# Fill tiles aligned to query blocks on two alternating banks, and a normalization in two halves

### Which function is being tuned?

```python
def _L0_attn_ref(x, Wq, bq, Wk, bk, Wv, bv, Wo, bo):
    q, k, v = heads(x @ Wq.T + bq), heads(x @ Wk.T + bk), heads(x @ Wv.T + bv)
    q = q * cos + rotate_half(q) * sin
    k = k * cos + rotate_half(k) * sin
    attn = softmax(einsum('bhqd,bhkd->bhqk', q, k) * D ** -0.5)
    out = einsum('bhqk,bhkd->bhqd', attn, v)
    return out.transpose(0, 2, 1, 3).reshape(B, S, E) @ Wo.T + bo

def _L0_ffn_ref(inputs, ln_w, ln_b, W1, b1, W2, b2):
    x = residual = bf16_round(inputs)
    h = mx_layernorm(x, ln_w, ln_b)
    h = mx_gelu(mx_linear(h, W1, b1))      # mx_linear(x, W, b): quantized x @ quantized W.T + b
    return bf16_round(residual + mx_linear(h, W2, b2))

xn = _layernorm(x)                         # x is 4 x 4096 x 2048
return x + _L0_attn_ref(xn, ...) + _L0_ffn_ref(xn, ...)
```

### What does the change do?

Fill tile `f` is now made entirely in block 17 + `f`: two fills in step 0, one in each of steps 1 to 14, none in step 15. Fill tiles and transposes share banks 6 and 7: in a block the fill tile has one of them and the transposes of the block before have the other, and they swap with every block. VectorE takes the fill tile right after the normalization of its block, and the transposes wait for this. The multiply of the normalization is split in two, one instruction for each bank of `av_sums`, each with its own signal; the next block's first value products are ordered by bank and wait for each half apart. The transposes move from step 2 to step 3.

```diff
-FILL0 = 17
-FILLS = [3, 2, 1, 1, 1, 1, 1, 1, 0, 0, 0, 0, 1, 1, 1, 2]
+FILL0 = 64 - NF
+FILLS = [2] + [1] * 14 + [0]
...
-        left = [(16 * (FILL0 + f) + i, FILLS[i]) for i in range(12, 16)]
-        left += [(16 * (FILL0 + f + 1) + i, FILLS[i]) for i in range(8)]
         kt = 0
-        for gv, n in left:
-            steps[gv] = [(f, kt + x) for x in range(n)]
+        for i, n in enumerate(FILLS):
+            steps[16 * (FILL0 + f) + i] = [(f, kt + x) for x in range(n)]
             kt += n
...
-    at_sums = psum[:, 6, :].bitcast(BF16)[:, 0:512]
+    def at_sums(gq):
+        return psum[:, 6 + gq % 2, :].bitcast(BF16)[:, 0:512]
+    def fill_bank(f):
+        return bk(6 + (FILL0 + f) % 2)
...
             def back(gq):
-                t.wait_ge(sem("v_an"), gq + 1)
-                if gq >= 1:
-                    t.wait_ge(sem("v_av"), gq)
+                t.wait_ge(sem("v_an"), 2 * gq + 2)
+                if gq >= FILL0:
+                    t.wait_ge(sem("v_fe"), gq - FILL0 + 1)
+                if gq >= 2:
+                    t.wait_ge(sem("v_av"), gq - 1)
...
                             if f == 0:
                                 t.wait_ge(sem("xla_ld"), 256)
-                            else:
-                                t.wait_ge(sem("v_fe"), f)
+                            t.wait_ge(sem("v_av"), FILL0 + f - 1)
...
-                    if i == 0 and gq >= 1:
-                        t.wait_ge(sem("v_an"), gq)
                     t.wait_ge(sem("s_p"), gv + 1)
-                    for k in range(2):
-                        kc = 2 * i + k
-                        for j in range(4):
+                    for half in range(2):
+                        if i == 0 and gq >= 1:
+                            t.wait_ge(sem("v_an"), 2 * gq - 1 + half)
+                        for k in range(2):
+                            kc = 2 * i + k
+                            for j in (2 * half, 2 * half + 1):
...
-                    if i == 2 and gq >= 1:
+                    if i == 3 and gq >= 1:
                         back(gq - 1)
...
-                rb = bass.AP(r4.tensor, r4.offset, [r4.ap[0], [2, 2], [1, 2], [0, D]])
-                v.tensor_tensor(an[:, s].rearrange("p (b j) d -> p b j d", b=2), av_sums[:, :, :, 0:D], rb,
-                                ALU.mult).then_inc(sem("v_an"), 1)
+                for b in range(2):
+                    rb = bass.AP(r4.tensor, r4.offset + 2 * b, [r4.ap[0], [1, 2], [0, D]])
+                    v.tensor_tensor(an[:, s, 2 * b:2 * b + 2, :], av_sums[:, b, :, 0:D], rb,
+                                    ALU.mult).then_inc(sem("v_an"), 1)
...
-                if 0 <= gq - FILL0 - 1 < NF:
-                    take_fill(gq - FILL0 - 1)
                 for m, part in PARTS[gq]:
                     prep(m, part)
                 normalize(gq)
+                if gq >= FILL0:
+                    take_fill(gq - FILL0)
```

More of the change, by code:

```diff
@@ L107 @@
 NF = 46
-FILL0 = 17
-FILLS = [3, 2, 1, 1, 1, 1, 1, 1, 0, 0, 0, 0, 1, 1, 1, 2]
+FILL0 = 64 - NF
+FILLS = [2] + [1] * 14 + [0]
 def fill_steps():
-    steps, done = {}, 0
+    steps = {}
     for f in range(NF):
-        left = [(16 * (FILL0 + f) + i, FILLS[i]) for i in range(12, 16)]
-        left += [(16 * (FILL0 + f + 1) + i, FILLS[i]) for i in range(8)]
         kt = 0
-        for gv, n in left:
-            steps[gv] = [(f, kt + x) for x in range(n)]
+        for i, n in enumerate(FILLS):
+            steps[16 * (FILL0 + f) + i] = [(f, kt + x) for x in range(n)]
             kt += n
@@ L569, in load_w1f, with store_h1 @@
                 sy.dma_start(w1f[f % 2][:].rearrange("p a b -> p (a b)"), w1q[f]).then_inc(sem(f"wf_ld{f % 2}"), 16)
+            def store_h1(f):
+                sy.wait_ge(sem("v_fe"), f + 1)
+                sy.dma_start(h1_h[f], h1s[:]).then_inc(sem("h1_st"), 16)
             load_p(0)
@@ L586, in _ @@
                     load_w1f(gq - FILL0 + 1)
-                if 0 <= gq - FILL0 - 1 < NF:
-                    f = gq - FILL0 - 1
-                    sy.wait_ge(sem("v_fe"), f + 1)
-                    sy.dma_start(h1_h[f], h1s[:]).then_inc(sem("h1_st"), 16)
+                if gq > FILL0:
+                    store_h1(gq - FILL0 - 1)
                 for m, part in PARTS[gq]:
@@ L598, in _ @@
             assert c == QB
+            store_h1(NF - 1)
             def load_xlt(tb):
@@ L732, in back @@
             def back(gq):
-                t.wait_ge(sem("v_an"), gq + 1)
-                if gq >= 1:
-                    t.wait_ge(sem("v_av"), gq)
+                t.wait_ge(sem("v_an"), 2 * gq + 2)
[3 more added lines that the diff above has]
+                    t.wait_ge(sem("v_av"), gq - 1)
                 for j in range(4):
-                    mm = t.transpose(at_sums[:, j * 128:(j + 1) * 128], an[:, gq % 2, j, :], ident[:])
+                    mm = t.transpose(at_sums(gq)[:, j * 128:(j + 1) * 128], an[:, gq % 2, j, :], ident[:])
                 mm.then_inc(sem("t_at"), 1)
@@ L761, in _ @@
                                 t.wait_ge(sem("xla_ld"), 256)
-                            else:
-                                t.wait_ge(sem("v_fe"), f)
+                            t.wait_ge(sem("v_av"), FILL0 + f - 1)
                             t.wait_ge(sem(f"wf_ld{f % 2}"), 16 * (f // 2 + 1))
-                        mm = t.matmul(bk(7), w1f[f % 2][:, :, kt], xla[:, kt, :], start=(kt == 0), stop=(kt == 15))
+                        mm = t.matmul(fill_bank(f), w1f[f % 2][:, :, kt], xla[:, kt, :], start=(kt == 0), stop=(kt == 15))
                         if kt == 15:
@@ L769, in _ @@
                         t.wait_ge(sem(f"v_ld{h % 2}"), 16 * (h // 2 + 1))
-                    if i == 0 and gq >= 1:
-                        t.wait_ge(sem("v_an"), gq)
                     t.wait_ge(sem("s_p"), gv + 1)
-                    for k in range(2):
-                        kc = 2 * i + k
-                        for j in range(4):
[L777 to L780, removed]
+                    for half in range(2):
[4 more added lines that the diff above has]
+                            for j in (2 * half, 2 * half + 1):
+                                mm = t.matmul(av_sums[:, half, j % 2, 0:D + 1],
+                                              pt[:, gv % 6, k * 512 + j * 128:k * 512 + (j + 1) * 128],
+                                              vhs[h % 2][:, kc, 0:D + 1],
+                                              start=(kc == 0 and j % 2 == 0), stop=(kc == 31 and j % 2 == 1))
                     mm.then_inc(sem("t_p"), 1)
-                    if i == 2 and gq >= 1:
+                    if i == 3 and gq >= 1:
                         back(gq - 1)
@@ L812, in _ @@
                         elif n < 6:
-                            t.wait_ge(sem("v_an"), 64)
+                            t.wait_ge(sem("v_an"), 128)
                         if wu == 0:
@@ L1271, in keep @@
                 v.wait_ge(sem("t_at"), gq + 1)
-                v.tensor_copy(av[:, h, qb * 512:(qb + 1) * 512], at_sums).then_inc(sem("v_av"), 1)
+                v.tensor_copy(av[:, h, qb * 512:(qb + 1) * 512], at_sums(gq)).then_inc(sem("v_av"), 1)
             def take_fill(f):
@@ L1280, in take_fill @@
                     v.wait_ge(sem("h1_st"), 16 * f)
-                v.tensor_scalar(h1s[:], bk(7), b1_s[:, f:f + 1], None, ALU.add).then_inc(sem("v_fe"), 1)
+                v.tensor_scalar(h1s[:], fill_bank(f), b1_s[:, f:f + 1], None, ALU.add).then_inc(sem("v_fe"), 1)
             for gq in range(64):
```

### What does the profiler show before the change?

One profiled execution on the slowest core, in us unless ns is written; L12 is line 12 of the kernel. 1 busy time (PEld: TensorE's weight loads), 2 busy tenths in 40 slices (PEclk: granted clock), 3 DMA queues, 4 the chain that ended last, 5 costly groups with the idle time before them and its releaser, 6 DMA issues.

```text
span 4647.8 us, 70764 instructions; the slowest of 8 cores (4618.6 to 4647.8 us)
## 1 busy us (share of the span) xinstructions
PE 4188.1 (90%) x25293; PEld 2527.6 (54%) x25792; DVE 2453.2 (53%) x3470; ACT 1735.2 (37%) x1854; POOL 416.9 (9%) x523
## 2 busy tenths in 40 slices
PE   3796899699897889999999979799999999999998
PEld 2343434344343566666666634366666666666665
DVE  3365778668767777777777636654004400440040
ACT  2413211221112899999999910131023003300300
POOL 1031333103120000000000000000100010001010
PEclk8898999899998999999999989899999999999998
DMA  9545344564666446454544488856655664556554
GB/s 221 179 100 153 101 105 120 138 177 107 166 148 192 153 143 186 169 175 157 184 156 176 135 225 240 232 158 200 195 169 151 198 209 149 172 176 196 163 190 138
DMA packets 259985, 778.69 MB, mean 168 GB/s; under 512 B 64720, under 2 KB 125728, under 8 KB 214336
## 3 DMA queue, kind: packets, MB, share of 16 engines
q1 hardware_dynamic: 166128, 580.71, 39.2%
q0 software_dynamic: 31504, 117.66, 12.1%
q10 hardware_dynamic: 62016, 75.77, 4.8%
HBM read 641.97 MB, written 174.06 MB: 176 GB/s over the span
## 4 chain that ended last, share of the span: by engine, by line
PE 65%; DVE 13%; DMA 10%; issue 5%; SPq 3%; ACT 2%; ACTq 1%; POOL 1%; DVEq 0%; POOLq 0%
PE psum L870 18%; PE psum L854 14%; PE psum L777 9%; PE psum L751 8%; PE psum L725 8%; PE psum L722 3%; PE psum L765 3%; DMA qin<-w1h 2%; DMA acc_h<-acs_d 2%; SPq L609 2%; DVE qin L1107 2%; DVE qam L1092 2%; DMA xb_a<-xs 2%; DMA xn_h<-xnb 1%; DVE t L1165 1%
## 5 line engine op out<-in xcount | busy, mean ns | idle before, releaser
L970 ACT ACTIVATE pt<-psum,cneg 128x1024 bf16<-128x1024 f32 x1024 | 1087.4, 1113 | 139.3 <-PE psum L751 136.0
L870 PE MATMUL psum<-g,w2t 128*128 128x512 bf16 x4015 | 891.9, 382 | 21.6 <-DMA w2t<-w2q 14.7
L870 PEld LDWEIGHTS psum<-g,w2t 128*128 128x128 bf16 x4096 | 588.9, 144 | 324.2 <-issue 22.3
L854 PE MATMUL psum<-xlt_b,w1t 128*128 128x512 bf16 x2006 | 440.5, 379 | 2.2
L1016 ACT ACTIVATE g<-psum,b_s 128x512 bf16<-128x512 f32 x210 | 144.0, 687 | 633.5 <-PE psum L854 485.2
L854 PEld LDWEIGHTS psum<-xlt_b,w1t 128*128 128x128 bf16 x2048 | 295.2, 144 | 146.8
L777 PEld LDWEIGHTS psum<-vh_a,pt 128*128 128x128 bf16 x4096 | 277.0, 98 | 172.2 <-issue 73.4
L777 PE MATMUL psum<-vh_a,pt 128*128 128x129 bf16 x4096 | 321.4, 222 | 53.2 <-DVE an L1265 52.8
L1032 ACT ACTIVATE h<-psum,b_s 128x512 bf16<-128x512 f32 x64 | 44.0, 687 | 864.8 <-PE psum L870 864.8
L896 ACT ACTIVATE sq<-stage 128x512 bf16<-128x512 bf16 x192 | 120.9, 630 | 653.1 <-POOL stage L398 653.1
L725 PE MATMUL psum<-xnt,w_a 128*128 128x512 bf16 x1503 | 346.5, 389 | 2.6 <-issue 1.2
(11 more groups left out here) (145 smaller groups left out, 4594.3 us busy)
## 6 DMA issues: line engine op xcount, KB each, us to landing
w2t<-w2q SPq DMA_DIRECT2D x128, 1024.0 KB, 6.0
w1t<-w1q SPq DMA_DIRECT2D x210, 512.0 KB, 3.6
qin<-w1h SPq DMA_DIRECT2D x64, 1024.0 KB, 9.2
qin<-w2h SPq DMA_DIRECT2D x50, 1024.0 KB, 7.1
w1q<-qout SPq DMA_DIRECT2D x64, 512.0 KB
w2q<-qout SPq DMA_DIRECT2D x24, 1024.0 KB
v_h<-stage ACTq DMA_DIRECT2D x32, 520.0 KB, 7.9
k_t<-stage ACTq DMA_DIRECT2D x32, 512.0 KB, 3.0
```

The source lines that it names most:

```text
L854: mm = t.matmul(bk(RING[n % 8]), w1t[:, c6 % 6, :, kt], xlt[tb % 2][:, kt, :], start=(kt == 0), stop=(kt == KT - 1))
L870: mm = t.matmul(bk(RING[n % 8]), w2t[:, m % 4, :, k], gsl[GSLOT[(tb, a)]][:, k, :], start=(a == 0 and k == 0), stop=(a == 1 and k == 31))
L970: sc.activation(pt[:, gp % 6, :], psum[:, 2 * (gp % 2):2 * (gp % 2) + 2, :].rearrange("p a b -> p (a b)"), AF.Exp, bias=cneg[:, h:h + 1], ...
```

### What were the times without the change?

| what | before |
|---|---|
| median of 3 runs | 5027.22 us (4655.06 to 5170.69) |
| the profiled execution's own time | 4649.36 us |
| its span | 4647.8 us, the slowest of 8 cores (4618.6 to 4647.8 us) |
| TensorE busy | 4188.1 us, 90% |
| VectorE busy | 2453.2 us, 53% |
| ScalarE busy | 1735.2 us, 37% |
| exponentials, L970, x1024 | 1087.4 us busy, 1113 ns each, 139.3 us idle before them |
| attention, first to last exponential | 1458.8 to 2683.3 us |

### What was expected?

TensorE was taken to set the pace where fills are woven into attention. Savings of 14 us over 46 fill blocks and perhaps 3 us in 17 others led from 4649 us to a forecast of 4634 us, range 4600 to 5130.

### What happened to the run time?

The kernel now needs 0.56% more time.

| what | before | after |
|---|---|---|
| ratio to before, 95% interval | | 1.0056 (1.0034 to 1.0077): slower by 0.56% |
| fastest run | 4638.44 us (42 runs) | 4666.32 us (40 runs) |
| median of all runs | 4961.04 us | 4710.59 us |
| the profiled execution's own time | 4649.36 us | 4677.7 us |
| span of its slowest core | 4647.8 us (core 0) | 4676.1 us (core 4) |

A forecast was written before the change was run, and what follows sets the result against it.

The forecast's parts named there:

- the earlier need for the weights: Fill blocks: each fill weight is wanted earlier; if TensorE waited 2.1 us a block for it, about 4745 us.
- a slow-down over 2%: Whole kernel against like runs: slower by over 2%, chance 0.04; within 2% had 0.92.
- VectorE's copy of the fill tile: Between normalization and the next block's work: if it made TensorE wait 2.1 us a block, about 4745 us.
- TensorE sets the pace where fills are woven in: Attention with fill tiles: TensorE busy 96.44 of 100 us at full clock, ScalarE 90.74.
- Fills cost 0.21 us each and 17.9 us of work a block: TensorE's work in an 18.85 us fill block: sixteen steps, sixteen fills at 0.21, 0.2 for transposes, 17.9 us.
- The boundary costs 0.55 instead of 0.5: nothing is won there: Start of a fill block: TensorE waits 0.4 us for the first half, 0.15 for the second, against 0.5 before.
- The even filling removes the 0.45 us of waiting for exponentials: Four steps without fills: most of TensorE's 0.45 us wait goes, 0.1 left; a block saves some 0.3 us.
- Blocks without fills gain 0.17 us from the halves: The 17 blocks without fills: the split normalization gives perhaps 0.17 us each, 3 us.
- Its gains, 14 and 3 us: Attention: 14 us saved over 46 fill blocks, 3 us in the 17 blocks without fills.
- three fifths: Share of the span that the prediction called untouched by the change.

### Why was the prediction wrong: the fill weights came too late?

**The main cause.** The changed kernel is 0.56% slower because TensorE waits for fill weights at the start of every second block. Before, the weights of a tile were loaded in one block and first used in step 12 of the next; now they are loaded in one block and first used in step 0 of the next, some 13 us sooner after the load. (Counted in blocks of the program, the first fill of a tile moved four steps later and its load a whole block later.) The load stayed where it was in SyncE's order: behind VectorE's quantization of the block before its use, and behind that quantization's 1 MB load and, every second block, its 1 MB store. So it was issued 7.3 us (median) before its first fill was wanted, where it had been 22.9 us, and landing took 8.7 us in the blocks with a store, 6.1 us in the others (core 4; 8.6 and 6.1 on core 0). In the trace this is 23 waits and 39.3 us on core 0, whose blocks were measured, where the kernel before had none. With that one load issued first and all else of the change kept, it was issued 19.9 us ahead, the waits were gone and the kernel was faster than before, ratio 0.9957 (0.9940 to 0.9975). The load's place makes the whole difference between slower by 0.56% and faster by 0.43%.

**The step that failed.** The prediction took 17.9 us of TensorE's work and its waits for VectorE and ScalarE as all that a block consists of, and added the changes of these. So it put the wait for fill weights at nothing. It named the earlier need for the weights only as a way in which it could go wrong, at 2.1 us a block or more, and gave a slow-down over 2% a chance of 0.04; it never put the time of the load's issue beside the time of the first fill. The rows were there before the change was made. In the kernel before, a tile's load was issued (2130.29 us) about 9 us behind the start of that block's products (2121.28 us) in a block of 18.8 us, which leaves under 10 us to the next one, and the view of the loads says how long they took to land, up to 11.0 us:

```profile
2130.29 0.32 SPq L569 DMA_DIRECT2D w1f_a<-w1q  x1
```

```profile
DMA to landing us min/median/max: 5.7/7.6/11.0
```

The wait turned out smaller than the figure named: only even tiles were late, and 39.3 us over 46 blocks is 0.85 us a block. The prediction also named VectorE's copy of the fill tile, now ahead of the next block's work, as something TensorE might wait for. TensorE did not wait for it, but the quantization that releases the load started 0.73 us later because of it.

**What the waits also cost.** The blocks 18 to 62 differ by 48.1 us between the changed kernel and the one with the load first (874.6 against 826.5), more than the 39.3 us of listed waits. The rest is the clock. In eight of the 23 blocks with a wait the granted clock in the 4 us behind it was 0.50 to 0.64, and these blocks were longer than 18.33 us and their wait by 1.2 to 2.7 us each, 12.5 us together. In the other fifteen the clock stayed at 1.00, and they were 0.1 to 0.2 us shorter than that, 2.9 us together, since the wait for the weights covers part of the boundary's own. Waits, clock and this saving make 48.9 us, against 48.1 measured. With the load issued first the granted clock over 1820 to 2640 us was 1.00, in the changed kernel 0.98.

**TensorE sets the pace where fills are woven in: right.** With the waits gone it was busy 99.21 of 100 us, ScalarE 96.05, so ScalarE follows closely.

**Fills cost 0.21 us each and 17.9 us of work a block: right.** The terms as given (sixteen steps of 0.89, sixteen fills of 0.21, 0.2 for the transposes) add up to 17.8; the steps measured with the weights in time (14 of 1.105 us with one fill, one of 0.89 without, one of 1.32 with two, 0.22 for the transposes) make 17.9. A typical block with its weights in time took 18.33 us, 17.9 and the 0.43 us of the boundary (1.65 us to the first products where 0.89 and two fills make 1.32, and 0.10 inside them).

**"The boundary costs 0.55 instead of 0.5: nothing is won there": too dear.** It was 0.43. The first half came 1.65 us after the last step's start, not 1.72, and the second cost 0.10, not 0.15. More to the point, the sum did not ask what each part gives by itself. The halves alone, put into the kernel before, took a fill block from 18.82 to 18.57 us; the even filling alone, with its weights in time, did the same. The even filling has one fill less in front of the wait, so alone it raises the boundary's wait from 0.5 to 0.7 us; the halves take it back. The prediction booked the two against each other and called the halves worth nothing in the blocks with fills.

**The even filling removes the 0.45 us of waiting for exponentials: right, and more fully.** The prediction left 0.1; with the weights in time TensorE's waits for ScalarE came to 0.2 us in all from 1790 us on. Before, the list of waits shows little of the 0.45 either (8.7 us in all, those without a named releaser counted in, 0.19 a block), as many are too short for it. The starts of the steps show it, here those without fills and the one behind them, in the kernel before:

```profile
2130.32 0.62 PE L777 MATMUL psum<-vh_a,pt 128*128 128x129 bf16 x8
...
2131.22 0.62 PE L777 MATMUL psum<-vh_a,pt 128*128 128x129 bf16 x8
...
2132.32 0.62 PE L777 MATMUL psum<-vh_a,pt 128*128 128x129 bf16 x8
...
2133.33 0.62 PE L777 MATMUL psum<-vh_a,pt 128*128 128x129 bf16 x8
...
2134.55 0.62 PE L777 MATMUL psum<-vh_a,pt 128*128 128x129 bf16 x8
```

They are 0.90, 1.10, 1.01 and 1.22 us apart, where TensorE's own work is three times 0.89 and, with one fill, 1.10: 0.46 us of waiting. The 0.45 also agrees with the run of the even filling alone: 0.25 us saved although the boundary's wait grew by 0.2. So a fill block whose weights are in time saves 0.49 us, where 0.3 was forecast.

**Blocks without fills gain 0.17 us from the halves: right by luck.** They went from 16.97 to 16.80 us. With the halves alone it was 16.70, so the halves gave 0.27, and the later transposes and alternating banks, which the prediction put at nothing, took back 0.1. The 3 us forecast for these blocks did not show in the sum: from the first exponential to the end of block 17 it was 359.2 us before and 364.1 after on core 0, since block 0 alone took 56.1 us in place of 49.6, a block whose time varies from run to run (48.7 to 52.0 us in the other three kernels).

**The time.** Forecast was 15 us less than before, measured 0.56% more, some 26 us. With the weights in time it was about 20 us less (0.43% of 4640), near the forecast, but by other terms: a fill block saved 0.49 us and not 0.3. Two slips of the working did not matter for the outcome. Its gains, 14 and 3 us, make 17 and not 15; and what lies outside attention is about three quarters of the span, not three fifths (attention is 1224.5 of 4647.8 us).

### What carries over to other kernels?

When a change moves the first use of a buffer earlier, put three times beside one another before any sum of engine work: when the load's issue is released, how long it takes to land with what is queued ahead of it, and when the first use now comes. A load whose buffer is free early belongs ahead of an instruction that waits for another engine on the same queue, not behind it. A wait that appears in every second period points at something done only in every second period, here a store of 1 MB.

### What did the runs show of the hardware?

- Two multiplies of 128x256 from PSUM took 420 ns each, the one of 128x512 took 692 ns, and the two one after the other spanned 0.76 us: splitting cost 0.07 us, not the 0.15 us that the single durations suggest.
- After a wait of 2.8 us in a stretch at full clock, TensorE ran 6 us at a granted clock of 0.50, its lower level. Of the 23 waits for fill weights on core 0, eight (1.98 to 3.75 us) were followed by 4 us at a mean granted clock of 0.50 to 0.64, fifteen (0.50 to 2.15 us) by 1.00: waits of about 2 us went either way. With the even filling and one multiply it waited 0.53 us at a block boundary, and the granted clock over 2100 to 2200 us stayed at 1.00.
- A load of 0.5 MB issued behind a store and a load of 1 MB each landed in 8.7 us (median), behind a load alone in 6.1. With the load issued first, the weights of odd tiles landed in 9.2 us and nothing waited: the time of issue decided, not the time to land.
- In blocks without fills the changed order of transposes and banks costs about 0.1 us (16.80 against 16.70 us with halves, 17.06 against 16.97 without). Nothing was run that separates the later step of the transposes from the alternating banks.
